# Two top-64 attention stages of a decoder on one core: the output sums move behind two key units, and a third key unit moves ahead of the flag's sum

## The diff under test

Only the order of work inside a slot changes, in both stages. On TensorE `sums` comes after the first two units, not ahead of them, and the third unit comes ahead of `flag` (and `turn`). On ScalarE `take_sums`, in the slots that end a chunk, comes after the second `weigh` and ahead of the flag's copy; it was first after the search. No instruction is added or taken out, and no size or wait value changes.

```diff
 # TensorE, slot
                 hq, cq, kq = quad_before(h, i)
                 ending = exists(h, i) and kq == 3
-                if exists(h, i):
-                    sums(hq, cq, kq)
                 todo = []
                 if producing:
                     hp, c, k = products_of(h, i)
                     todo = [(hp, c, j) for j in QUADS[k]]
                 for x in todo[0:2]:
                     unit(*x)
+                if exists(h, i):
+                    sums(hq, cq, kq)
+                for x in todo[2:3]:
+                    unit(*x)
                 if settles(h, i):
                     it = (i - SET) % QT
                     flag(h * QT + i - SET, it, 4 * hq + cq if exists(h, i) else 0)
                     if it % 4 == 3:
                         turn(h if i >= SET else h - 1, it // 4)
-                for x in todo[2:3]:
-                    unit(*x)
                 if ending:
                     combine(hq, cq, h * QT + i - SET + 1 if settles(h, i) else H * QT)
 # ScalarE, slot
                 ending = exists(h, i) and quad_before(h, i)[2] == 3
-                if ending:
-                    take_sums(*quad_before(h, i)[0:2])
                 todo = []
...
                 for x in todo[1:2]:
                     weigh(*x)
+                if ending:
+                    take_sums(*quad_before(h, i)[0:2])
                 if settles(h, i):
                     flag(h * QT + i - SET, it)
                     if it % 4 == 3:
```

## The program it belongs to

```python
scores = jnp.einsum('bhqd,bhkd->bhqk', q, k) / scale
top_scores, top_idx = jax.lax.top_k(scores, 64)
w = jax.nn.softmax(top_scores, axis=-1)
out = jnp.einsum('bhqk,bhqkd->bhqd', w, v_of_top_idx)
x = layernorm(x + out @ Wo.T + bo)
```

## Where the time went without the edit

| | us |
|---|---|
| median of three runs | 9845.44 |
| lowest and highest | 9834.27, 9868.88 |
| the profiled execution's own time | 9871.3 |
| its span | 9869.5 |
| TensorE busy in the span | 7384.9 (75%) |
| VectorE busy | 6915.2 (70%) |
| ScalarE busy | 4440.3 (45%) |
| GpSimd busy | 3933.2 (40%) |

### Profiler output for the unedited kernel

One profiled execution on the slowest core, in us unless ns is written; L12 is line 12 of the kernel. 1 busy time (PEld: TensorE's weight loads), 2 busy tenths in 40 slices (PEclk: granted clock), 3 DMA queues, 4 the chain that ended last, 5 costly groups with the idle time before them and its releaser, 6 DMA issues. The chain is left out here.

```text
span 9869.5 us, 164232 instructions
## 1 busy us (share of the span) xinstructions
PE 7384.9 (75%) x30924; PEld 2873.3 (29%) x30924; DVE 6915.2 (70%) x47725; ACT 4440.3 (45%) x8379; POOL 3933.2 (40%) x2613
## 2 busy tenths in 40 slices
PE   6888557766666656999677777767767889999983
PEld 2222222222222223565222222222223422222222
DVE  2655289999999996455599999999997243343323
ACT  1444145556565554111466666656656422222220
POOL 1000044445444443122255555545544035555550
PEclk7888655555555556899665655556655899999986
DMA  2000200000000000000100000000000311111103
GB/s 59 22 23 18 45 7 7 7 4 7 4 7 4 7 4 2 26 19 6 36 5 8 4 8 4 8 4 4 8 4 2 134 39 38 31 28 38 31 16 81
DMA packets 85578, 199.43 MB, mean 20 GB/s; under 512 B 25265, under 2 KB 39599, under 8 KB 80815
## 3 DMA queue, kind: packets, MB, share of 16 engines
q1 hardware_dynamic: 73390, 174.17, 6.5%
q10 hardware_dynamic: 11264, 16.79, 0.7%
HBM read 123.17 MB, written 66.95 MB: 19 GB/s over the span
## 5 line engine op out<-in xcount | busy, mean ns | idle before, releaser
L2097 DVE TENSOR_REDUCE l1xc_part_max<-l1xc_by_query 128x1 f32<-128x512 f32 (+1 forms) x1024 | 558.2, 571 | 898.1 <-PE l1xc_by_query L1956 881.8
L768 DVE MAX8 l1ac_cand<-l1ac_score 128x8 f32<-128x32 f32 x8192 | 957.3, 185 | 50.9 <-ACT l1ac_score L675 25.1
L2055 ACT ACTIVATE l1xc_prob<-l1xc_less_max 128x512 f32<-128x512 f32 (+1 forms) x832 | 451.2, 594 | 1147.8 <-PE l1xc_less_max L1970 982.2
L768 DVE MAX8 l1ac_cand<-keep_xT 128x8 f32<-128x32 f32 x8192 | 953.9, 184 | 4.4
L768 DVE MAX8 l0xc_cand<-l0xc_score 128x8 f32<-128x25 f32 (+1 forms) x8192 | 894.4, 176 | 43.7 <-ACT l0xc_score L675 29.1
L550 POOL TENSOR_SCALAR l1ac_lost<-l1ac_score,l1ac_tops 128x2048 bf16<-128x2048 f32 x128 | 695.6, 5434 | 527.6 <-DVE l1ac_tops L787 484.8
L703 ACT ACTIVATE l1ac_prob<-l1ac_less_max 128x512 f32<-128x512 f32 x1024 | 602.3, 592 | 665.2 <-PE l1ac_less_max L596 661.3
L768 DVE MAX8 l0xc_cand<-keep_xT 128x8 f32<-128x25 f32 (+1 forms) x8192 | 896.2, 177 | 4.4
L550 POOL TENSOR_SCALAR l1ac_lost<-keep_xT,l1ac_tops 128x2048 bf16<-128x2048 f32 x128 | 695.9, 5437 | 365.3 <-DVE l1ac_tops L787 365.3
L1918 POOL TENSOR_TENSOR l1xc_total<-l1xc_total,l1xc_prob 128x2048 f32<-128x2048 f32 (+1 forms) x176 | 793.9, 4511 | 71.7 <-POOL l1xc_v_tile L1928 71.4
L703 ACT ACTIVATE l0xc_prob<-l0xc_less_max 128x512 f32<-128x512 f32 (+1 forms) x832 | 489.0, 592 | 648.7 <-PE l0xc_less_max L596 647.9
(11 more groups left out here) (461 smaller groups left out, 15142.9 us busy)
## 6 DMA issues: line engine op xcount, KB each, us to landing
l1xc_k<-wide_k SPq DMA_DIRECT2D x32, 400.2 KB, 5.2
moe_w<-in_L_ffn_mlp_w_dram SPq DMA_DIRECT2D x16, 512.0 KB, 4.1
wide_q<-l1xp_full SPq DMA_DIRECT2D x8, 1024.0 KB, 3.9
wide_q_parts<-l1xp_parts SPq DMA_DIRECT2D x16, 512.0 KB, 5.6
l1xc_q_hm<-wide_q_parts SPq DMA_DIRECT2D x32, 256.0 KB, 3.8
l1xc_q<-wide_q SPq DMA_DIRECT2D x32, 256.0 KB, 5.6
wide_sums<-l1xc_o_out ACTq DMA_DIRECT2D x64, 128.0 KB, 2.3
l1xf_num<-wide_sums SPq DMA_DIRECT2D x16, 512.0 KB, 11.5
```

The costliest lines, as they stand in the source:

```text
L768: seg = nc.vector.max(new[:, j:8 * NSEG:NSEG], score[i % 4][:, a:a + w])
L2055: nc.scalar.activation(prob[0:n, buf(j), c], yP[c % 2][0:n], ACT.Exp).then_inc(y_taken, 1)
L2097: nc.vector.tensor_reduce(part_max[:, i % 2, c:c + 1], a_bank(i, c)[:, 0:w], AX.X, ALU.max).then_inc(a_taken, 1)
```

## On the chip

The edit saved 1.7% of the run time.

| | before | after |
|---|---|---|
| median | 9857.16 us (four runs, 9834.27 to 9875.64) | 9678.94 us (four runs, 9673.36 to 9687.61) |
| ratio | | 0.9829, 95% interval 0.9808 to 0.9849 |
| own time of the profiled execution | 9871.3 us | 9678.4 us |

What follows compares the result with a forecast made beforehand. VectorE was taken to set the pace in both stages; 50 us of flag waits saved with 2048 keys and 24 us with 1601, together about 70 to 75 us (0.7%), gave 9773 us, range 9730 to 9828.

Steps and rivals of the forecast that it cites:

- VectorE sets the pace in both stages, and the sums ahead of the first unit delay the flag for which it waits: Both stages: VectorE busy 2472.5 of 2573 and 2610.6 of 2778 us; sums take 1.94 us before the first unit.
- At most 100 and 167 us of VectorE's idle time could be recovered: Ceiling on the gain from VectorE's idle time: 100 us with 1601 keys, 167 us with 2048.
- The reachable wait is 98.3 us in 47 waits and 39.1 us in 14: VectorE's flag waits that TensorE's order can reach: 98.3 us in the 2048-key stage, 39.1 us in the 1601-key one.
- Each wait keeps about 0.5 us for reading the flag: VectorE's flag waits: a floor of about 0.5 us each, 23.5 us over the 2048-key stage's 47, leaving 75 us.
- The waits are cut by 1.7 to 2.5 us each, which makes 50 + 24 us: Flag waits: 2048 keys, longest cut 1.7 to 2.5 us, short ones vanish, 50 us; 1601 keys, 14 x 1.7 = 24 us.
- Nothing but the flag depends on the order: Outside the two stages' flag waits: the rest of the kernel stays, so the gain is about 70 to 75 us.
- In slots that begin a chunk, the first unit may wait longer for the row maxima by DMA, and the kernel end near 9910 us: 128 chunk-beginning slots: everything about 1.5 us later, a third reaching VectorE, no gain; slower by over 0.3% given 0.06.
- The copy of the sums, ahead of the flag, gives back some 0.6 us in slots that end a chunk: ScalarE, slots that end a chunk: copying the sums before the flag gives back some 0.6 us.
- The third unit ahead of the flag doesn't hold the flag up: TensorE, slot: neither the moved sums nor the third unit holds up the flag's matmul; no cost was counted.

## Looking back

### Why the prediction was right in direction and wrong in size

The main cause, as the runs show it: before the change TensorE added up the output sums (1.94 us) between the scores' search and the first unit of a slot, while ScalarE stood idle (2.35 us in the slot looked at). That made the common slot of TensorE and ScalarE about as long as VectorE's, and with 2048 keys longer: with VectorE's reading of the flag left out, the old order still took 2674 us there, for 2517 us of VectorE's work. So they kept arriving late with the flag, and VectorE idled 173 us right behind its 512 reads of it in the two top-64 stages. With the sums behind two units, ScalarE's way from the first scores to the flag shrank from 8.33 to 6.36 us in that slot (by 1.7 us in the mean with 2048 keys, 1.5 with 1601), the flag came 2.4 to 2.7 us ahead of its reading (median; 0.9 and 0.3 us before), and those 173 us became 5. The two stages lost 174 us, the kernel 178 us (9857.16 to 9678.94, ratio 0.9829, interval 0.9808 to 0.9849).

Point by point:

- *VectorE sets the pace in both stages, and the sums ahead of the first unit delay the flag for which it waits*: right. With the sums moved alone and the third unit left where it was, the kernel took 9667.5 us, the whole gain. With the change in and one more 2 us pass on ScalarE ahead of the flag it took 9839.54 us, none of the gain by the times (25 of 174 us in the stages' traces).
- *At most 100 and 167 us of VectorE's idle time could be recovered*: that bound held. 47 and 116 us were.
- *The reachable wait is 98.3 us in 47 waits and 39.1 us in 14*: this step failed. It took only those waits that the tile view gives to the flag by name, 137 us, where 173 us stood behind the reads and went. In VectorE's own view of waits the line behind the check (L789, with its steps in other rounds) had 186.7 us of idle time, 108.4 of it under "issue" (65.0 us with 1601 keys, 43.4 us with 2048), and that fell to 17.3 and 2.6 us. A wait for the flag can show up as issue there: with 1601 keys this view gave no wait at all to the flag, yet 71 of 256 reads came within 0.15 us of the flag's copy.
- *Each wait keeps about 0.5 us for reading the flag*: this step failed as well, 23.5 us of the sum in the second stage. Before the change there was such a floor: whenever VectorE idled for the flag, its next step came 0.78 us or more behind the end of the flag's copy. The read takes 0.30 us in both kernels (median of the register loads, 0.304 and 0.303 us), but after the change it costs VectorE next to nothing: 4.8 us of idle time behind 512 reads. If the flag is early enough, the sequencer reads it while VectorE still works on what was queued before. The Trainium skill, "Advanced Engine Details and Errata", section "Sequencer Loop", says that other engine instructions can be read and queued while a control instruction is executed; the trace agrees, with loads of 0.30 us and, in the changed kernel's 2048-key stage, no idle time behind 239 of 255 loads of a running slot, at most 0.34 us behind the others.
- *The waits are cut by 1.7 to 2.5 us each, which makes 50 + 24 us*: this is the step that cost the most. The size of one cut was about right (1.97 us in the slot shown, 1.7 and 1.5 us in the mean), the way it was summed was wrong. The sum treated the waits as separate events. They were lag that passed from slot to slot: TensorE and ScalarE started a slot late because the one before had ended late. Once each slot is about 2 us shorter, the lag is gone before it is passed on: ScalarE starts 226 of 256 slots with 2048 keys when VectorE allows it, and 22 did before. So even the longest waits, one a head behind the turn of the loop (3.20 us in the mean with 2048 keys, 2.48 us with 1601, 91 us in all), fell to about 1.5 us in all, not by 1.7 us each. The move of the third unit alone shows the same from the other side: it leaves the way from the first scores to the flag as long as it was (8.1 us with 2048 keys), yet brought the kernel to 9749.6 us and the stages down by 65 us. The waits behind the turn of the loop stayed with it (85 of 91 us), the others fell from 82 to 24 us. In numbers, the forecast's 74 us and the 173 us differ by 40 us of named waits taken as uncut, 23.5 us of reading, and 36 us of waits without the flag's name.
- *Nothing but the flag depends on the order*: implied by a sum made of flag waits, and refuted for one stage. With VectorE's reading of the flag left out (and the full searches that it can call for), the old order took 2674 us in the 2048-key stage and the new one 2571, though the new one also had the higher granted clock (0.69 and 0.59), whose share isn't shown; VectorE's wait had moved from the flag to the scores, 146.1 + 19.0 us. In the 1601-key stage the two orders then differed by 9 us only, so there it was nearly all the flag.
- *In slots that begin a chunk, the first unit may wait longer for the row maxima by DMA, and the kernel end near 9910 us*: it didn't happen. TensorE's weight load ahead of the first unit waited 53.2 us in 32 such slots with 1601 keys and 8.3 us in 5 with 2048; after the change no wait for that DMA is left. What feeds it, the turn of the maxima, stands behind the flag's sum and came sooner with it.
- *The copy of the sums, ahead of the flag, gives back some 0.6 us in slots that end a chunk*: about right. The way to the flag shrank by 1.5 us in those slots and by 1.8 in the others with 2048 keys, and by 0.8 and 1.7 us with 1601, in the mean.
- *The third unit ahead of the flag doesn't hold the flag up*: not quite. ScalarE now waits for the flag's matmul 75 times, 24.4 us in all, with 2048 keys, and 233 times, 83.9 us, with 1601 (4 times, 1.1 us, and 66 times, 18.4 us, before). The flag's median lead was 2.96 and 3.27 us with the sums moved alone and is 2.69 and 2.44 us with both moves. It costs nothing, as the flag is still early, and it gains nothing on top of the sums: 9667.5 us without it, 9678.94 us with it, measured in different sessions with ratios of 0.9823 and 0.9829.

### What to carry to other kernels

When one engine sets the pace at 94 to 96% busy, compare the length of a whole cycle of the others with its own before pricing its waits. If the two are nearly equal, the waits can be lag handed from cycle to cycle, and a cut of x in each cycle can remove waits longer than x whole, as here. The count of cycles in which the feeding engine waits for the pacing one is a hint of which it is (22 of 256 here, then 226), but no proof: with the flag late again behind the changed order it was 146, and the gain was gone. Of two cuts in the same cycle the second may be worth nothing. Add up the idle time ahead of the step behind a check, whatever releaser the view names, "issue" included.

### What the runs showed of the hardware

- Reading a flag into a register takes VectorE's sequencer 0.30 us, but the engine idles for it only if the flag isn't well ahead of the end of its queued work. In one slot of the kernel before, the flag's copy ended at 7006.79, some 0.56 us before VectorE ran out of queued work, and VectorE still idled for 0.53 us, until 7007.88. In all waits for the flag in that kernel, the next step came 0.78 us or more behind the end of the flag's copy. Where the queued work of the 2048-key stage lasted over 1 us longer than that copy, the idle time was 0.16 us at most (86 reads).
- TensorE's granted clock rose from 0.56 to 0.62 and from 0.59 to 0.69 in the stages, and its busy time fell by 98 and 230 us, with the same matmuls in another order. With the sums moved alone it was 0.62 and 0.65. The higher clock didn't bring the gain by itself: with the late flag, 0.67 in the 2048-key stage went with 2769 us, and with the sums moved alone 0.65 went with 2654 us. In the slot of the changed kernel shown above the first units and the sums ran at a granted clock of 0.50 (1.2 GHz), 0.63 us a matmul of 512 columns, and the units behind the flag at 1.00 (2.4 GHz), 0.38 us. In the same slot before the change the matmuls of the first two units took 0.63 us each too, so the way to the flag didn't get shorter by the clock there.
